# Last attention stage: squares of the queries folded onto 64 rows, output matmuls of the first four batches behind the first half only, queries ahead of scores in each fourth head

## The chip, the core and the metric

One core of a Trainium2 chip runs the whole program: four attention layers and four feed-forward layers over 8 batches of 128 tokens with 512 channels. TensorE (PE) multiplies matrices into PSUM; its weight loads are listed apart as PEld. VectorE (DVE), ScalarE (ACT) and GpSimd (POOL) do the elementwise work, SyncE (SP) starts the transfers. The engines run on their own and wait for one another through semaphores. The metric is the device time of one execution in microseconds.

## The reference

Only the last attention layer is touched. It attends from the 128 normed tokens of a batch to 256 positions (128 of a context, 128 of the tokens themselves), with 32 heads of queries and 8 heads of keys and values, each of 128 channels:

```
x = x + _L3_xattn_ref(_layernorm(x, axis=-1), ctx_4096, L3_xattn_Wq, ...)

def _L3_xattn_ref(latents, context, Wq, Wk, Wv, Wo, q_norm_w, k_norm_w):
    kv = jnp.concatenate([context, latents], axis=1)
    q = (latents @ Wq)...; k = (kv @ Wk)...; v = (kv @ Wv)...
    q = rms_norm(q, q_norm_w)
    k = rms_norm(k, k_norm_w)
    scores = jnp.einsum('bhgqd,bhkd->bhgqk', qg, k) * scale
    probs = jax.nn.softmax(scores.astype(jnp.float32), axis=-1)
    out = jnp.einsum('bhgqk,bhkd->bhgqd', probs, v)
    return out @ Wo
```

The `rms_norm` of a query needs the sum of the squares of its 128 channels. The kernel keeps queries turned (channels on the partitions, all 8 x 128 = 1024 tokens along the row), so that sum runs across partitions and is made on TensorE.

## The kernel before

`latent_attention_stage` is one block with a list of instructions for each engine, written out by hand. Within an engine they run in order. A loop over 32 heads h works in a skew: while head h's softmax weights are turned and applied, the scores of head h+1 and the queries of head h+2 are made, and a quarter of the next key and value head (`latent_part(h)`, there for h up to 26).

On PE one turn of the loop is: `transpose_weights(h, 0)` and `(h, 1)`, `scores(h+1, 0)` and `(h+1, 1)`, `queries(h+2, 0)`, `transpose_weights(h, 2)` and `(h, 3)`, `scores(h+1, 2)` and `(h+1, 3)`, `keys_and_values` (two tiles), `queries(h+2, 1)`, `weigh(h, 0)` and `(h, 1)` (weights times values), `squares_of_queries(h+2)`; then after an odd head `output` for 8 batches (two heads times their part of Wo), and last `turned_keys`. A "half" of the queries or of a head's output is 512 of the 1024 tokens, that is four batches.

- `queries_hi` (ACT) squares a half of the queries from PSUM into `q2` (L1236) and then copies it to `qt` (L1237). `squares_of_queries` (PE, L1102) waits for both squares and multiplies each of the eight 128 x 128 blocks of `q2` with a column of ones. `mean_squares` (DVE) takes the sums, and POOL raises them to -1/2 (L1011).
- `rest_of_queries` (DVE, L1350) and `rest_of_o` (DVE, L1377) take the low parts of the split numbers, after ACT's high parts (L1237, L1309).
- `output` multiplies `ot`, the weighed values. Before the first of the eight PE waits for `o_taken` of both halves of the odd head.
- `scores(h+1, t)` needs the turned keys of its key head (`rest_of_keys`, DVE L1344) and, for t of 2 and 3, that `exps` (ACT, L1250) has emptied the score tile of t - 2.
- Tiles of PE's results in `pa` go round four banks. `tile_of` makes a new tile wait until the tile four places earlier has been read. The order of the tiles in an odd head is queries, key-value tile 0, key-value tile 1, queries, squares, outputs, turned keys; in an even head the outputs are missing. A key-value tile is free when ACT's `keep_values` (L1231) has copied the values out of it, and in ACT's list that stands behind both copies of the head's output (L1309):

```
last = tiles[n - LATENT_RING]
if last[0] == "kv":
    pe.wait_ge(kept, kept_count[last])
```

POOL splits weights in two instructions each (L999, L1001), multiplies the softmax weights with their inverse sums (L1006), and makes the two roots (L1011, L1016).

Of the kernel before, what the change touches and what calls it, by code (L numbers as in the profile page):

```python
# [24 lines left out]
ALU = mybir.AluOpType  # L25
# [875 lines left out]
def latent_attention_stage(nc, x, ident, ctx_t, h_t, free_at, pieces_in, kq_norm_in):  # L901
# [5 lines left out]
    def at(offset, name, shape, dt=F32):  # L907
        return nc.alloc_sbuf_tensor_at(f"a3_{name}", shape, dt, offset=free_at + offset)
# [11 lines left out]
    raw = at(108 * KB, "raw", [P, 4, D])  # L920
    q2 = at(116 * KB, "q2", [P, NT])
    kn = at(120 * KB, "kn", [P, 2, 4, P])
# [3 lines left out]
    def next_at(name, shape):  # L926
        size = int(np.prod(shape[1:])) * 4
        place[0] += -(-size // 32) * 32
        return at(place[0] - -(-size // 32) * 32, name, shape)
# [3 lines left out]
    kss, kms, krs = (next_at(n, [P, 2, 4]) for n in ("kss", "kms", "krs"))  # L933
    ones, kw, kqw = next_at("ones", [P, 1]), next_at("kw", [P, 1]), next_at("kqw", [P, 2])
    space = next_at("space", [P, 11 * NB])
# [7 lines left out]
    raw_loaded = [st.sem(f"raw_loaded{n}") for n in range(4)]  # L943
    (kqw_loaded, const_set, kw_ready, split_own, split_done, a_ready, kv_copied, kept, q_hi, kt_hi, taken, squared, ss_ready, qsc_ready,
     ks_own, ks_ready, krs_ready, kn_ready, s_ready, shift_ready, exp_done, inv_ready, norm_done, t_ready, pt_done,
     o_ready, o_hi, o_taken, own, own_norm, h_ready, hp_ready, h_hi, h_lo) = (st.sem(n) for n in (
         "kqw_loaded const_set kw_ready split_own split_done a_ready kv_copied kept q_hi kt_hi taken squared ss_ready qsc_ready "
         "ks_own ks_ready krs_ready kn_ready s_ready shift_ready exp_done inv_ready norm_done t_ready pt_done "
# [17 lines left out]
    with nc.Block() as block:  # L966
# [11 lines left out]
        def _(pool):  # L978
# [40 lines left out]
            nc.gpsimd.memset(half[:, :], -0.5).then_inc(const_set, 1)  # L1019
            nc.gpsimd.memset(ones[:, :], 1.0).then_inc(const_set, 1)  # L1020
            split(("k", 0))
            split(("v", 0))
            pool.wait_ge(const_set, 2)
            norm.rstd_on_gpsimd(nc, pool)
# [32 lines left out]
        def _(pe):  # L1057
# [40 lines left out]
            def squares_of_queries(head):  # L1098
                out = tile_of(("ss", head))
                pe.wait_ge(squared, 2 * head + 2)  # L1100
                for b in range(NB):
                    ins = nc.tensor.matmul(out[:, b:b + 1], q2[:, b * P:(b + 1) * P], ones[:, :], start=True, stop=True)  # L1102
                ins.then_inc(a_ready, 1)
# [41 lines left out]

            def output(n, b):
                out = tile_of(("o", n, b))
                for i in range(2):
                    ins = mm3(nc, out, lambda p: ot[:, i, p, b * P:(b + 1) * P], lambda p: wo[:, i, p, :], i == 0, i == 1)
                ins.then_inc(a_ready, 1)  # L1150
# [15 lines left out]
            turned_keys(0, 3)  # L1166
            pe.wait_ge(const_set, 2)
            squares_of_queries(0)
# [10 lines left out]
            for h in range(H):  # L1179
                part = latent_part(h)  # L1180
                transpose_weights(h, 0)
                transpose_weights(h, 1)
                if h + 1 < H:
                    scores(h + 1, 0)
                    scores(h + 1, 1)
                if h + 2 < H:
                    queries(h + 2, 0)
# [19 lines left out]
                if h % 2:  # L1207
                    pe.wait_ge(split_done, split_count["o", h])
                    pe.wait_ge(o_taken, 2 * h + 2)
                for key in latent_outputs(h):  # L1210
# [5 lines left out]
        def _(act):  # L1216
# [16 lines left out]
            def queries_hi(head, half):  # L1233
                key, cols = ("q", head, half), slice(half * BANK, (half + 1) * BANK)
                act.wait_ge(a_ready, made_count[key])
                nc.scalar.activation(q2[:, cols], bank(key), ACT.Square).then_inc(squared, 1)  # L1236
                nc.scalar.activation(qt[:, HI, cols], bank(key), ACT.Copy).then_inc(q_hi, 1)  # L1237
# [78 lines left out]
        def _(dve):  # L1316
# [30 lines left out]
            def rest_of_queries(head, half):  # L1347
# [3 lines left out]
                                        ).then_inc(taken, 1)  # L1351

            def mean_squares(head):
                key = ("ss", head)
                dve.wait_ge(a_ready, made_count[key])
                nc.vector.tensor_scalar(qms[:, :], bank(key)[:, 0:NB], P * 1e-6, None, ALU.add).then_inc(ss_ready, 1)
                dve.wait_ge(ss_ready, head + 1)
                dve.sem_inc(taken, 1)
# [27 lines left out]

            dve.wait_ge(const_set, 2)
            norm.stats_on_vector(nc, Steps(dve, own_norm), x)
# [11 lines left out]
            for part in range(2, 4):  # L1400
# [4 lines left out]
                norm_keys(0, part)  # L1405
            rest_of_queries(0, 0)
            rest_of_queries(0, 1)
            rest_of_keys(0, 2)
# [7 lines left out]
            shifts(0, 3)  # L1416
            inverse(0, 1)
            rest_of_queries(1, 1)
            sum_keys(*latent_part(-1), 0)
# [4 lines left out]
            for h in range(H):  # L1424
# [15 lines left out]
                if part:  # L1440
                    sum_keys(*part, 0)
                    sum_keys(*part, 1)
                    norm_keys(*part)
                if h + 2 < H:
                    rest_of_queries(h + 2, 1)
                rest_of_o(h, 0)
# [1813 lines left out]
```

## Time and profile before

| What | Before |
| --- | --- |
| median of 3 runs | 3216.49 us (3211.46 to 3218.92) |
| the profiled execution, its own time | 3217.37 us |
| its span, first to last instruction | 3215.5 us |
| mean granted TensorE clock | 0.941 of full speed |
| PE busy | 2912.2 us, 91% of the span |
| DVE, ACT, POOL busy | 62%, 42%, 41% |
| the stage of the change | from about 2199 to 3100 us of the span |

Busy shares are means over all stages; what the change is worth is read from its stage alone, from who waits for whom there. PE's matmuls overlap in the pipeline, so the length of a group of them is best read from its start to the start of the next group.

### The profile page before, as it was taken

The numbers are of one execution on the slowest core, as the hardware profiler recorded it, in microseconds if no ns is written. First come the engines' busy times: TensorE is split into PE (matmuls) and PEld (weight loads), VectorE is DVE, ScalarE is ACT, GpSimd is POOL, SyncE is SP. The second block draws the span as 40 slices with busy tenths as digits, with TensorE's granted clock in tenths as the row PEclk, the third lists the DMA queues.
The fourth block names the chain that finished last, engine by engine and source line by source line (L and its number), as shares of the span: only waits on it lengthen the run. The fifth ranks groups of instructions, "written<-read, shape, count | busy, mean of one in ns | idle before, by whom it ended". The sixth has DMA issues, their size and how long they took to land. (4 is left out here: it accounts for less than half of the span.)

```text
span 3215.5 us, 44808 instructions
## 1 busy us (share of the span) xinstructions
PE 2912.2 (91%) x16404; PEld 2526.5 (79%) x16404; DVE 1977.6 (62%) x3545; ACT 1362.0 (42%) x3376; POOL 1328.4 (41%) x1180
## 2 busy tenths in 40 slices
PE   7999999999865778489999998998999999999967
PEld 6888888888753776377888887887999999999955
DVE  5777777777753555767988886335444444444453
ACT  4656556656511443123444443222444434444520
POOL 6555445554313551246555552002443434443430
PEclk9999999999967776699999999999999999999988
DMA  4122112221021000211111112100011101010000
GB/s 130 45 60 65 56 51 60 62 62 49 24 79 41 10 7 1 59 40 47 43 43 40 38 37 90 44 29 27 27 27 27 27 18 30 24 27 21 17 27 26
DMA packets 77816, 131.86 MB, mean 41 GB/s; under 512 B 10016, under 2 KB 23584, under 8 KB 77216
## 3 DMA queue, kind: packets, MB, share of 16 engines
q1 hardware_dynamic: 68096, 112.09, 11.7%
q10 hardware_dynamic: 9504, 16.91, 1.6%
q8 instruction: 133, 2.18, 0.3%
q14 instruction: 83, 0.68, 0.1%
HBM read 114.23 MB, written 14.75 MB: 40 GB/s over the span
## 5 line engine op out<-in xcount | busy, mean ns | idle before, releaser
L89 PE MATMUL a_pa<-a_wo,a_ot 128*128 128x512 f32 x2304 | 538.6, 391 | 10.3 <-issue 7.5
L89 PEld LDWEIGHTS a_pa<-a_wo,a_ot 128*128 128x128 f32 x2304 | 429.6, 188 | 105.9 <-issue 13.0
L359 DVE SCALAR_TENSOR_TENSOR a_nf_acc<-a_nf_t,a_nf_acc 128x512 f32<-128x512 bf16 (+1 forms) x462 | 402.5, 871 | 46.8 <-ACT a_nf_t L313 15.9
L313 ACT ACTIVATE a_nf_t<-a_nf_w,a_nf_shifts 128x512 bf16<-128x512 f32 (+1 forms) x495 | 321.8, 708 | 178.7 <-DVE a_nf_w L343 149.4
L89 PE MATMUL a_pa<-h_t,a_wqk 128*128 128x512 f32 x1536 | 373.7, 396 | 1.7 <-DVE h_t L770 1.7
L89 PEld LDWEIGHTS a_pa<-h_t,a_wqk 128*128 128x128 f32 x1536 | 282.3, 189 | 56.6 <-DVE h_t L770 1.9
L89 PE MATMUL a_pa<-a_wv,ctx_t 128*128 128x512 f32 x960 | 234.3, 403 | 38.6 <-POOL a_wv L1617 23.0
L89 PEld LDWEIGHTS a_pa<-a_wv,ctx_t 128*128 128x128 f32 x960 | 183.7, 194 | 78.2 <-POOL a_wv L1617 24.3
L89 PE MATMUL a_pa<-ctx_t,a_wqk 128*128 128x512 f32 x960 | 224.6, 390 | 1.2 <-POOL a_wqk L1617 1.0
L89 PEld LDWEIGHTS a_pa<-ctx_t,a_wqk 128*128 128x128 f32 x960 | 179.7, 188 | 39.6 <-POOL a_wqk L1617 2.4
L1006 POOL TENSOR_TENSOR a_prob<-a_prob,a_inv 128x512 f32<-128x512 f32 x128 | 130.6, 1042 | 182.5 <-DVE a_inv L1372 182.5
L89 PE MATMUL a_pa<-h_t,a_wq 128*128 128x512 f32 x768 | 186.6, 392 | 0.0
L1250 ACT ACTIVATE a_prob<-a_pscore,a_shift,a_qsc 128x256 f32<-128x256 f32 x256 | 141.2, 561 | 64.8 <-DVE a_shift L1366 64.6
L89 PEld LDWEIGHTS a_pa<-h_t,a_wq 128*128 128x128 f32 x768 | 140.6, 189 | 26.6
L1385 DVE TENSOR_TENSOR x<-a_pa,x 128x512 f32<-128x512 f32 x128 | 88.5, 692 | 97.0 <-PE a_pa L89 97.0
L119 POOL MEMSET a_space<- 128x8 f32 x4 | 0.4, 105 | 323.6 <-POOLq L83 323.3
L1824 ACT ACTIVATE a_prob<-a_pscore,a_shift 128x128 f32<-128x128 f32 x256 | 90.5, 369 | 100.7 <-DVE a_shift L1893 100.7
L89 PE MATMUL f_pg<-h_t,f_wt 128*128 128x512 f32 x528 | 124.3, 391 | 0.0
L706 ACT ACTIVATE a_prob<-a_prob,a_shift 128x128 f32<-128x128 f32 x256 | 99.8, 391 | 57.6 <-DVE a_shift L783 57.6
L1142 PEld LDWEIGHTS a_ptv<-a_pt,a_v 128*128 128x128 f32 x1024 | 119.1, 192 | 2.4
L527 POOL TENSOR_SCALAR a_wqk<-a_raw 128x512 fp32r<-128x512 f32 x64 | 52.6, 822 | 163.0 <-PE a_pa L89 163.0
L546 POOL TENSOR_TENSOR a_prob<-a_prob,a_inv 128x512 f32<-128x512 f32 x64 | 66.6, 1042 | 128.1 <-DVE a_inv L790 127.9
(358 smaller groups left out, 6188.1 us busy)
## 6 DMA issues: line engine op xcount, KB each, us to landing
a_raw<-in_a_w SPq DMA_DIRECT2D x288, 256.0 KB, 2.6
a_nf_w<-in_nf ACTq DMA_DIRECT2D x32, 256.0 KB, 2.7
nf_rounded<-a_nf_acc ACTq DMA_DIRECT2D x32, 256.0 KB, 2.0
f_rows<-nf_rounded SPq DMA_DIRECT2D x22, 256.0 KB, 2.9
ctx_kept<-ctx_t SPq DMA_DIRECT2D x1, 4096.0 KB, 16.2
ctx_t<-ctx_kept SPq DMA_DIRECT2D x1, 4096.0 KB, 14.3
f_cols<-nf_rounded SPq DMA_DIRECT2D x11, 256.0 KB, 3.8
a_ctx_raw<-in_ctxt SPq DMA_DIRECT2D x4, 512.0 KB, 6.5
```

What stands on the lines that cost most here:

```text
L89: ins = nc.tensor.matmul(out, lhs(a), rhs(b), start=first and i == 0, stop=last and i == 2)
L119: nc.gpsimd.memset(self.half, -0.5).then_inc(self.half_set, 1)
L313: self.nc.scalar.activation(self.t[:, m % NF4_RING, cols], self.w[:, p % 2, cols], ACT.Identity, bias=self.shifts[:, u - 2:u - 1], scale=s ...
L359: ins = nc.vector.scalar_tensor_tensor(acc, t, c, acc, inner, outer)
L527: nc.gpsimd.tensor_scalar(dst[:, HI], src, 1.0, 0.0, ALU.mult, ALU.add).then_inc(split_own, 1)
L546: nc.gpsimd.tensor_tensor(prob[:, bs, :], prob[:, bs, :], inv[:, bs, None].broadcast_to([P, 4, P]), ALU.mult).then_inc(norm_done, 1)
L706: ins = nc.scalar.activation(prob[:, b, :], prob[:, b, :], ACT.Exp, bias=shift[:, b:b + 1], accum_out=total[:, b:b + 1])
L1006: nc.gpsimd.tensor_tensor(prob[:, bs, :], prob[:, bs, :], inv[:, bs, None].broadcast_to([P, 2, 2 * P]), ALU.mult).then_inc(norm_done, 1)
L1142: ins = nc.tensor.matmul(ptv[:, t, i * P:(i + 1) * P], v[:, head // 4 % 2, b, s, :], pt[:, b // 2, col:col + P], start=s == 0, stop=s == 1)
L1250: ins = nc.scalar.activation(prob[:, b, :], pscore[:, t % 2, i * 2 * P:(i + 1) * 2 * P], ACT.Exp, bias=shift[:, b:b + 1], scale=qsc[:, b:b ...
L1385: nc.vector.tensor_tensor(x[:, b, :], bank(key), x[:, b, :], ALU.add).then_inc(taken, 1)
L1824: ins = nc.scalar.activation(prob[:, b, :], pscore[:, t, i * P:(i + 1) * P], ACT.Exp, bias=shift[:, b:b + 1], accum_out=total[:, b:b + 1])
```

## The change

Three edits, all in `latent_attention_stage`.

1. ACT no longer squares a half of the queries in one instruction over 128 rows, but in two over 64 rows each. Half 0 goes to rows 0 to 63 of `q2` and half 1 to rows 64 to 127, the two row halves of the channels side by side. A new DVE instruction (`fold_squares`) adds the two, so that 64 rows of sums remain for each half. PE then multiplies four blocks instead of eight, with two columns that are one on rows 0 to 63 and on rows 64 to 127.
2. `output` waits for itself: batches 0 to 3 for the first half of the odd head's output, batches 4 to 7 for the second.
3. In heads 3, 7, ..., 27 `queries(h+2, 0)` stands ahead of `scores(h+1, 0)` on PE. ACT's and DVE's lists keep their order.

```
-    q2 = at(116 * KB, "q2", [P, NT])
+    q2 = at(116 * KB, "q2", [P, 2, BANK])
...
-            nc.gpsimd.memset(ones[:, :], 1.0).then_inc(const_set, 1)
+            nc.gpsimd.memset(sides[:, :], 0.0).then_inc(const_set, 1)
+            for side in range(2):
+                pool.wait_ge(const_set, side + 2)
+                nc.gpsimd.memset(sides[64 * side:64 * side + 64, side:side + 1], 1.0).then_inc(const_set, 1)
+            pool.wait_ge(const_set, 4)
...
             def squares_of_queries(head):
                 out = tile_of(("ss", head))
-                pe.wait_ge(squared, 2 * head + 2)
-                for b in range(NB):
-                    ins = nc.tensor.matmul(out[:, b:b + 1], q2[:, b * P:(b + 1) * P], ones[:, :], start=True, stop=True)
+                pe.wait_ge(folded, head + 1)
+                for i in range(4):
+                    ins = nc.tensor.matmul(out[:, 2 * i:2 * i + 2], q2[:, 0, i * P:(i + 1) * P], sides[:, :],
+                                           start=True, stop=True)
...
             def output(n, b):
+                pe.wait_ge(o_taken, 4 * n + 3 + b // 4)
...
+                if h % 4 == 3 and h + 2 < H:
+                    queries(h + 2, 0)
                 if h + 1 < H:
                     scores(h + 1, 0)
                     scores(h + 1, 1)
-                if h + 2 < H:
+                if h % 4 != 3 and h + 2 < H:
                     queries(h + 2, 0)
...
                 if h % 2:
                     pe.wait_ge(split_done, split_count["o", h])
-                    pe.wait_ge(o_taken, 2 * h + 2)
...
-                nc.scalar.activation(q2[:, cols], bank(key), ACT.Square).then_inc(squared, 1)
+                for rows in range(2):
+                    nc.scalar.activation(q2[64 * half:64 * half + 64, rows, :], bank(key)[64 * rows:64 * rows + 64, :],
+                                         ACT.Square).then_inc(squared, 1)
                 nc.scalar.activation(qt[:, HI, cols], bank(key), ACT.Copy).then_inc(q_hi, 1)
...
+            def fold_squares(head):
+                dve.wait_ge(squared, 4 * head + 4)
+                nc.vector.tensor_tensor(q2[:, 0, :], q2[:, 0, :], q2[:, 1, :], ALU.add).then_inc(folded, 1)
...
                 if h + 2 < H:
+                    fold_squares(h + 2)
                     rest_of_queries(h + 2, 1)
                 rest_of_o(h, 0)
                 rest_of_o(h, 1)
```

In the order of the built program the third edit shows on PE at the end of head 2 and in head 3. `a_q` is the tile of the squares, `a_kn` the keys to be turned, `a_prob` the softmax weights, `a_pscore` the scores, `a_wq` the weights of the queries. Before:

```order
L1102 MATMUL a_pa<-a_ones,a_q_23066 128x1 x8
L1087 MATMUL a_pa<-ident,a_kn 128x128 x4
L1132 MATMUL a_ptv<-ident,a_prob 128x128 x8
L89 MATMUL a_pscore<-a_kt,a_qt 128x256 x12
L89 MATMUL a_pa<-h_t,a_wq 128x512 x12
```

After:

```order
L1106 MATMUL a_pa<-a_sides,a_q_23066 128x2 x4
L1091 MATMUL a_pa<-ident,a_kn 128x128 x4
L1137 MATMUL a_ptv<-ident,a_prob 128x128 x8
L89 MATMUL a_pa<-h_t,a_wq 128x512 x12
L89 MATMUL a_pscore<-a_kt,a_qt 128x256 x12
```

The twelve query matmuls and the twelve of the first two scores have changed places, and the eight one-column matmuls have become four of two columns.

On DVE the fold stands at the end of each head (head 2 here) between the norming of the keys and the rest of the queries' second half. Before:

```order
L1336 TENSOR_TENSOR a_kn<-a_kn,a_krs 128x512
L1350 TENSOR_TENSOR a_qt<-a_pa,a_qt 128x512
L1377 TENSOR_TENSOR a_ot<-a_ptv,a_ot 128x512 x2
L1356 TENSOR_SCALAR a_qms<-a_pa 128x8
L1344 SCALAR_TENSOR_TENSOR a_kt<-a_pa,a_kw,a_kt 128x4x128
```

After:

```order
L1345 TENSOR_TENSOR a_kn<-a_kn,a_krs 128x512
L1364 TENSOR_TENSOR a_q_23066<-a_q_23066 128x512
L1359 TENSOR_TENSOR a_qt<-a_pa,a_qt 128x512
L1392 TENSOR_TENSOR a_ot<-a_ptv,a_ot 128x512 x2
L1369 TENSOR_SCALAR a_qms<-a_pa 128x4x2
L1353 SCALAR_TENSOR_TENSOR a_kt<-a_pa,a_kw,a_kt 128x4x128
```

One 128 x 512 addition is new, and the rests of the queries and of the output stand behind it. For head 0, ahead of the loop, it stands between the rests of the two query halves, and the rests of the last two key tiles follow.

## Rows read from the trace of the kernel before

**Rows 1.** The page: busy time and share of the span by engine.

```profile
PE 2912.2 (91%) x16404; PEld 2526.5 (79%) x16404; DVE 1977.6 (62%) x3545; ACT 1362.0 (42%) x3376; POOL 1328.4 (41%) x1180
```

**Rows 2.** A stretch of nine heads: length, busy by engine, granted clock, DMA share, GB/s.

```profile
2400.00:2700.00 300.00, 297.93 (x2058) 274.85 (x2057) 131.57 (x264) 135.26 (x362) 129.42 (x123) 1.00 0.09 26
```

**Rows 3.** Groups of instructions, 2256 to 3090 us: busy us, mean ns, idle before.

```profile
L1142 PE MATMUL a_ptv<-a_pt,a_v 128*128 128x128 f32 x1024 | 119.5, 275 | 0.0
...
L1102 PE MATMUL a_pa<-a_ones,a_q 128*128 128x1 f32 x496 | 57.2, 245 | 0.0
...
L1231 ACT ACTIVATE a_v<-a_pa 128x256 f32<-128x256 f32 x56 | 18.5, 384 | 0.0
```

**Rows 4.** Timeline, end of odd head 11: start, us, engine, line [idle before].

```profile
2579.60 0.60 ACT L1236 ACTIVATE a_q<-a_pa 128x512 f32<-128x512 f32 x1 [2.09 <-PE a_pa L89]
...
2580.55 1.27 POOL L1001 TENSOR_TENSOR a_wq<-a_raw,a_wq 128x512 fp32r<-128x512 f32 x1
...
2582.97 1.84 PE L1102 MATMUL a_pa<-a_ones,a_q 128*128 128x1 f32 x16
2583.17 0.60 ACT L1309 ACTIVATE a_ot<-a_ptv 128x512 fp32r<-128x512 f32 x1 [1.19 <-PE a_ptv L1142]
2583.67 0.66 ACT L1231 ACTIVATE a_v<-a_pa 128x256 f32<-128x256 f32 x2
2583.80 0.69 DVE L1377 TENSOR_TENSOR a_ot<-a_ptv,a_ot 128x512 fp32r<-128x512 f32 x1 [1.09 <-ACT a_ot L1309]
...
2584.68 11.20 PE L89 MATMUL a_pa<-a_wo,a_ot 128*128 128x512 f32 x48
```

**Rows 5.** Waits, 2256 to 3090 us: us in total, times, longest.

```profile
PEld a_pscore L89 <- DVE a_kt L1344: 6.5, 7, 0.9
```

**Rows 6.** Timeline, head 30, which makes no queries.

```profile
3066.39 1.04 PE L1132 MATMUL a_ptv<-ident,a_prob 128*128 128x128 f32 x8
...
3067.80 0.20 ACT L1250 ACTIVATION_READ_ACCUMULATOR a_prob<-a_pscore,a_shift,a_qsc 128x1 f32 x1
...
3068.11 0.77 PEld L89 LDWEIGHTS a_pscore<-a_kt,a_qt 128*128 128x128 f32 x6 [0.92 <-issue]
...
3069.20 0.78 PEld L89 LDWEIGHTS a_pscore<-a_kt,a_qt 128*128 128x128 f32 x6 [0.32 <-issue]
```

**Rows 7.** Timeline, the last outputs of the stage.

```profile
3085.25 0.69 DVE L1377 TENSOR_TENSOR a_ot<-a_ptv,a_ot 128x512 fp32r<-128x512 f32 x1 [4.67 <-ACT a_ot L1309]
3086.41 0.60 ACT L1309 ACTIVATE a_ot<-a_ptv 128x512 fp32r<-128x512 f32 x1 [1.19 <-PE a_ptv L1142]
...
3087.83 11.17 PE L89 MATMUL a_pa<-a_wo,a_ot 128*128 128x512 f32 x48 [1.46 <-issue]
```

**Rows 8.** Timeline, first stage: a DVE product of two SBUF tiles beside POOL.

```profile
274.83 1.29 POOL L529 TENSOR_TENSOR a_wv<-a_raw,a_wv 128x512 fp32r<-128x512 f32 x1
275.04 1.64 DVE L343 TENSOR_TENSOR a_nf_w<-a_nf_w,a_nf_inv 128x512 f32<-128x512 f32 x1
276.09 1.06 POOL L527 TENSOR_SCALAR a_wqk<-a_raw 128x512 fp32r<-128x512 f32 x1
```

**Rows 9.** Timeline, ahead of the loop, head 0.

```profile
2245.50 1.86 PEld L1102 LDWEIGHTS a_pa<-a_ones,a_q 128*128 128x128 f32 x16
...
2245.55 1.27 POOL L1001 TENSOR_TENSOR a_wq<-a_raw,a_wq 128x512 fp32r<-128x512 f32 x1
...
2246.51 1.40 DVE L1344 SCALAR_TENSOR_TENSOR a_kt<-a_pa,a_kw,a_kt 128x512 fp32r<-128x512 f32 x2
...
2247.97 1.70 PE L89 MATMUL a_pscore<-a_kt,a_qt 128*128 128x256 f32 x12 [0.52 <-DVE a_kt L1344]
```

**Rows 10.** Timeline, ahead of the loop, head 1: the pause of turned keys.

```profile
2265.84 0.63 PE L1087 MATMUL a_pa<-ident,a_kn 128*128 128x128 f32 x4 [1.63 <-DVEq L1358]
```

**Rows 11.** Two windows behind that pause (columns of rows 2).

```profile
2267.00:2270.00 3.00, 3.00 (x17) 3.00 (x15) 1.60 (x3) 1.48 (x4) 2.36 (x3) 0.52 0.00 0
2270.00:2273.00 3.00, 3.00 (x14) 2.38 (x13) 1.03 (x3) 2.10 (x8) 0.54 (x1) 0.92 0.28 93
```

More of the change, by code:

```diff
@@ L933, in latent_attention_stage @@
     kss, kms, krs = (next_at(n, [P, 2, 4]) for n in ("kss", "kms", "krs"))
-    ones, kw, kqw = next_at("ones", [P, 1]), next_at("kw", [P, 1]), next_at("kqw", [P, 2])
+    sides, kw, kqw = next_at("sides", [P, 2]), next_at("kw", [P, 1]), next_at("kqw", [P, 2])
     space = next_at("space", [P, 11 * NB])
@@ L943, in latent_attention_stage @@
     raw_loaded = [st.sem(f"raw_loaded{n}") for n in range(4)]
-    (kqw_loaded, const_set, kw_ready, split_own, split_done, a_ready, kv_copied, kept, q_hi, kt_hi, taken, squared, ss_ready, qsc_ready,
+    (kqw_loaded, const_set, kw_ready, split_own, split_done, a_ready, kv_copied, kept, q_hi, kt_hi, taken, squared, ss_ready, folded, qsc_ready,
      ks_own, ks_ready, krs_ready, kn_ready, s_ready, shift_ready, exp_done, inv_ready, norm_done, t_ready, pt_done,
      o_ready, o_hi, o_taken, own, own_norm, h_ready, hp_ready, h_hi, h_lo) = (st.sem(n) for n in (
-         "kqw_loaded const_set kw_ready split_own split_done a_ready kv_copied kept q_hi kt_hi taken squared ss_ready qsc_ready "
+         "kqw_loaded const_set kw_ready split_own split_done a_ready kv_copied kept q_hi kt_hi taken squared ss_ready folded qsc_ready "
          "ks_own ks_ready krs_ready kn_ready s_ready shift_ready exp_done inv_ready norm_done t_ready pt_done "
@@ L1019, in _ @@
             nc.gpsimd.memset(half[:, :], -0.5).then_inc(const_set, 1)
-            nc.gpsimd.memset(ones[:, :], 1.0).then_inc(const_set, 1)
+            nc.gpsimd.memset(sides[:, :], 0.0).then_inc(const_set, 1)
[3 more added lines that the diff above has]
+            pool.wait_ge(const_set, 4)
             split(("k", 0))
             split(("v", 0))
-            pool.wait_ge(const_set, 2)
+            pool.wait_ge(const_set, 4)
             norm.rstd_on_gpsimd(nc, pool)
@@ L1166, in _ @@
             turned_keys(0, 3)
-            pe.wait_ge(const_set, 2)
+            pe.wait_ge(const_set, 4)
             squares_of_queries(0)
@@ L1355, in mean_squares @@
                 dve.wait_ge(a_ready, made_count[key])
-                nc.vector.tensor_scalar(qms[:, :], bank(key)[:, 0:NB], P * 1e-6, None, ALU.add).then_inc(ss_ready, 1)
+                nc.vector.tensor_scalar(qms[:, :].rearrange("p (s i) -> p i s", s=2),
+                                        bank(key)[:, 0:NB].rearrange("p (i s) -> p i s", s=2), P * 1e-6, None, ALU.add
+                                        ).then_inc(ss_ready, 1)
                 dve.wait_ge(ss_ready, head + 1)
@@ L1385, in add_output @@
                 nc.vector.tensor_tensor(x[:, b, :], bank(key), x[:, b, :], ALU.add).then_inc(taken, 1)
-            dve.wait_ge(const_set, 2)
+            dve.wait_ge(const_set, 4)
             norm.stats_on_vector(nc, Steps(dve, own_norm), x)
@@ L1406, in _ @@
             rest_of_queries(0, 0)
+            fold_squares(0)
             rest_of_queries(0, 1)
@@ L1417, in _ @@
             inverse(0, 1)
+            fold_squares(1)
             rest_of_queries(1, 1)
```

## The prediction

> **What bounds the kernel now.** I read the busy shares first, then the stage of the change in windows, then the groups of its instructions, then who waits for whom in it, and last the timeline of single heads. PE is busy for 91% of the span [rows 1]. In the loop over heads it is the bound without any doubt: of 300 us it works 297.9, at the full 2.4 GHz, while DVE, ACT and POOL work 44%, 45% and 43% of it [rows 2]. So a microsecond of PE work that goes saves a microsecond, as long as what PE does next is ready. The reader should look in the timeline for that: what comes ready just behind the work that is removed.
>
> **Edit 1, what it removes.** A head's squares are 16 records on PE (eight matmuls of two), from 2582.97 to the next group at 2584.68: 1.71 us [rows 4]. Eight records are left. With two columns instead of one their price is between that of one column, 57.2 us / 496 = 0.115 us busy, and that of 128 columns, 119.5 / 1024 = 0.117 us [rows 3]; I take the first, so 0.86 us goes per head.
>
> **What is late then.** The output matmuls behind the squares of an odd head (the turned keys in an even one) take the bank that key-value tile 0 held, and wait until ACT has kept its values. ACT does that after its copy of the output's second half: the copy starts at 2583.17, the keeping at 2583.67, and it lasts 0.38 [rows 3, 4]. It ends at 2584.05. From ACT's end to PE's next weight load it takes 0.11 us (3067.80 + 0.20 to 3068.11 [rows 6]), so PE goes on at 2584.16, 1.19 us behind the start of the squares. Now that is hidden under the 1.71 us; then it is not. Of 0.86 us a head saves 0.50 (PE's own start is some hundredths behind the load). The 27 heads 0 to 26 have such tiles: 27 x 0.50 = **13.5 us**. Heads 27 and 29 have none and save 0.86 each. In head 28 the second pair of transposes comes about 0.86 + 0.4 us behind the start of the squares and wants the output's second half, which DVE ends 0.83 + 0.69 = 1.52 behind it [rows 4]: 0.3 is waited, 0.55 saved. Together **2.3 us**.
>
> **What it adds.** ACT squares half the rows, 512 columns as before. No row has such a square; the nearest is the 0.60 us of the whole one [rows 4], and I take that for each half, with the next start 0.50 behind (as 2583.17 to 2583.67). Bounds: nothing (if rows counted, both cost one) and 1.2 us each. The fold is a DVE addition of two SBUF tiles; its bounds are 0.69 us, as of a subtraction of that size [rows 4], and 1.64, as of a product of two SBUF tiles that begins while POOL works [rows 8]. That product ends 0.55 us behind POOL's instruction (274.83 + 1.29 to 276.68), and POOL's next is the one held up (1.06 us). I take the second, because POOL subtracts weights just then: the second square ends at 2579.60 + 0.50 + 0.60 = 2580.70, POOL works from 2580.55 to 2581.82 [rows 4], so the fold ends at 2582.37. PE wants it at about 2582.9: hidden by the 3.4 us of `weigh`, with 0.5 us to spare. With squares of 1.2 us it would be some 2582.6, still in time. Behind the fold in DVE's list stand the rest of the queries, 0.69, and of the output's first half, 0.69: ready at 2583.75, a microsecond later than now, and PE's outputs want it at 2584.16. The longer squares also delay ACT's exps by half a microsecond, under six microseconds of key-value matmuls. These additions cost nothing.
>
> **Edit 2.** In odd heads PE waits today for the second half, ready at 2583.80 + 0.69 = 2584.49 [rows 4], hidden by 0.2 us. With edit 1 alone that would leave 0.14 us of the saving in an odd head; edit 2 lets the 0.50 above stand. It earns something of its own once: the last outputs of the stage start at 3087.83, just behind the second half's rest. PE is free 0.20 us before ACT's copy at 3086.41 (as 2582.97 to 2583.17 [rows 4]), and the first half is ready at 3085.25 + 0.69 = 3085.94 [rows 7]. They start at 3086.21: **1.6 us** earlier. The second half comes in 1.5 us and four batches of outputs cover 5.6.
>
> **Edit 3.** In heads 3 to 27 the scores wait 0.93 us for the turned keys, 6.5 us in seven heads [rows 5]. Queries ahead hide that. But the same queries now stand between scores 1 and the next transposes, and they hide something there: scores 2 need the exps of scores 0. Head 30 shows it, since it makes no queries: behind two scores and the transposes PE's loads pause 0.92 us until the exps' end at 3068.00, and 0.32 once more for scores 3 [rows 6]. ACT and DVE keep their lists, exps ahead of squares, so the new order runs as head 30 does. 7 x (1.24 - 0.93) = **2.2 us lost**.
>
> **Ahead of the loop.** Here nothing hides the fold of head 0. PE loads the first squares at 2245.50, 0.11 us behind ACT's second square, as above. Then that square ends 0.50 later, at 2245.89, POOL subtracts until 2245.55 + 1.27 = 2246.82, and the fold ends at 2247.37. The rest of the queries (0.69, some 0.08 overlapped) and the two key rests of 1.40 us, now begun at 2246.51, follow; the scores start at some 2249.4 instead of 2247.97 [rows 9]: **1.4 us lost**. Bound below: without waiting for POOL 0.6. PE is idle for nearly 3 of 4 us there. In head 1's pause of 1.63 us behind its squares the granted clock fell to 1.2 GHz soon after [rows 10, 11]: 3 x 0.48 + 3 x 0.08 = 1.7 us of work lost. I expect the same here once more: **1.7 us lost**, or nothing. Head 1 itself gains nothing, its turned keys wait for something else. The extra memsets lie ahead of the first weights.
>
> **The sum.** - 13.5 - 2.3 - 1.6 + 2.2 + 1.4 + 1.7 = - 12.1 us. The profiled execution took 3217.4 us, 0.9 above the median of the three, so 3205.3, and I say 3205 us. 0.2% or 6.4 us is about what a measurement of this kernel can tell from no change.
>
> **The rivals.** *The pause of edit 3 does not come.* Then edit 3 earns its 6.5 and the time is 3205.3 - 8.7 = 3196.6. Exps that end a microsecond sooner would do it; nothing in head 30 delays them that is missing in the others. *The kept values do not hold PE*: 27 x 0.36 more, 3195.6. It would need `keep_values` to end sooner; all its inputs are old by then, but ACT's list puts it behind the output's copy, and that waits for the end of `weigh`.
>
> *PE's clock falls at the new pauses.* A fall like that one [rows 11] costs 1.7 us. If it comes in each of the seven fourth heads, with 1.24 us of pauses, that is 11.9 us and the time 3217, no change; seven falls are the point from which this decides. If it comes at the 27 short pauses too, 34 x 1.7 = 58 us, 3263, slower. Against it: the clock stays full over nine heads [rows 2], though each has 1.71 us of one-column matmuls and seven heads of the loop a 0.93 us pause [rows 5]; afterwards the squares and their pause make 1.2 us. The Trainium skill speaks for it: TensorE: Matmul & The Clock Gate, section "A second HAM failure mode: psum-queue depth-cycling", says that small idle times of the engine between groups of matmuls, where they are frequent enough, make the clock go back and forth between its two levels. By that the time is the 3263; no row of the loop bears it out so far.
>
> *Edit 1 does not do what it says*, because the fold comes so late that the squares wait as long as they were shortened: it would have to end 1 us later than I have it. Where POOL's splits of queries, keys and values stand in a row (six heads) DVE could lose to each of them; in the one such place shown it is served behind the first [rows 8]. All heads at once: 3219.
>
> **How the numbers follow.** My forecast, 3201 to 3210: 0.64. Edit 3 without its pause 0.07, kept values without effect 0.05: both faster. The clock in the fourth heads 0.09, no change; in all heads 0.03, slower. The late fold 0.04, half of it the same and half slower. For 0.08 I have no name; 0.04 faster, 0.02 the same, 0.02 slower. Faster 0.80, the same 0.13, slower 0.07. The range from 3195 to 3213 takes in the two faster rivals and, above, a few falls of the clock.
>
> **What would show it.** Squares of 8 records; from their start to the outputs or turned keys 1.2 us, with ACT's L1231 of before as what is waited for (0.86 would make the second rival right, 1.7 the last). A fold that takes over a microsecond in most heads. No more wait for turned keys in the fourth heads, and loads that pause there for scores 2 and 3, 1.2 us together. Last outputs 1.6 us nearer to the weighing. The first scores of head 0 some 1.4 us later, with a fall of the clock. I am wrong if the clock in the loop is below 2.4 GHz, or if PE waits for the fold.

## The result, and the profile after

The changed kernel takes 3205.45 us (median of 10 runs, 3201.63 to 3211.44) beside 3216.80 us for the kernel before (10 runs): 11.35 us less, ratio 0.9967, 95% interval 0.9957 to 0.9977. The forecast was 3205. The profiled execution took 3203.63 us, its span is 3201.8 us, 13.7 shorter than before. The page's busy shares, which answer to [rows 1]:

```profile
PE 2892.1 (90%) x16148; PEld 2504.7 (78%) x16148; DVE 2011.8 (63%) x3577; ACT 1402.5 (44%) x3440; POOL 1332.1 (42%) x1182
```

PE has 256 records less (four matmuls of two records in each of 32 heads), DVE 32 instructions and ACT 64 instructions more. Heads are counted by turns of the loop, as in the prediction: the squares at the end of turn h are those of the queries of head h + 2. The "fourth heads" are 3, 7, ..., 27. The groups of the stage (2190 to 3100 us: busy us, mean ns, idle before) tell what the new instructions cost:

```profile
L1106 PE MATMUL a_pa<-a_sides,a_q 128*128 128x2 f32 x256 | 30.6, 241 | 2.1 <-DVE a_q L1364 2.1
...
L1364 DVE TENSOR_TENSOR a_q<-a_q 128x512 f32<-128x512 f32 x32 | 45.2, 1413 | 28.7 <-ACT a_q L1244 28.7
...
L1244 ACT ACTIVATE a_q<-a_pa 64x512 f32<-64x512 f32 x128 | 75.7, 591 | 64.0 <-PE a_pa L89 62.3
```

A matmul of two columns is as long as one of one column was (241 and 245 ns). A square of 64 rows is as long as one of 128 rows was (0.59 and 0.60 us). The fold has a mean of 1.41 us: 1.52 or 1.53 in every head from 0 to 26, and 0.69 in heads 27 to 29. The two ahead of the loop take 1.33 and 0.69.

The end of an odd head in the timeline, which answers to [rows 4] (start, us, engine, line, idle before):

```profile
2577.33 1.27 POOL L1001 TENSOR_TENSOR a_wq<-a_raw,a_wq 128x512 fp32r<-128x512 f32 x1
...
2577.63 1.52 DVE L1364 TENSOR_TENSOR a_q<-a_q 128x512 f32<-128x512 f32 x1 [0.86 <-ACT a_q L1244]
...
2579.76 0.95 PE L1106 MATMUL a_pa<-a_sides,a_q 128*128 128x2 f32 x8
2579.96 0.60 ACT L1318 ACTIVATE a_ot<-a_ptv 128x512 fp32r<-128x512 f32 x1 [1.19 <-PE a_ptv L1147]
2580.45 0.66 ACT L1238 ACTIVATE a_v<-a_pa 128x256 f32<-128x256 f32 x2
...
2580.95 0.30 PEld L89 LDWEIGHTS a_pa<-a_wo,a_ot 128*128 128x128 f32 x2 [0.32 <-issue]
2580.98 0.47 PE L89 MATMUL a_pa<-a_wo,a_ot 128*128 128x512 f32 x1 [0.27 <-ACT a_v L1238]
```

The fold begins beside POOL's subtraction, ends 0.55 us behind it (2577.33 + 1.27 = 2578.60; 2577.63 + 1.52 = 2579.15), and still lies 0.6 us ahead of the squares. From the squares to the outputs it is 1.22 us instead of 1.71, and PE waits there for the kept values. The waits of the stage (us in total, times, longest) say that this is so in all of heads 0 to 26: 13 times ahead of outputs, and 14 times ahead of turned keys, where it is 1.13 us from the squares to the keys.

```profile
PE a_pscore L89 <- ACT a_prob L1259: 5.7, 8, 0.7
PE a_pa L89 <- ACT a_v L1238: 3.4, 13, 0.3
...
PE a_pa L1091 <- ACT a_v L1238: 2.4, 14, 0.2
```

The first of these lines is edit 3's. Eight times (seven fourth heads and head 30) the scores now wait for exps, where [rows 5] had 6.5 us of waiting for turned keys. A fourth head in the weight loads of PE:

```profile
2562.39 1.61 PEld L89 LDWEIGHTS a_pscore<-a_kt,a_qt 128*128 128x128 f32 x12
2563.95 0.90 PEld L1137 LDWEIGHTS a_ptv<-ident,a_prob 128*128 128x128 f32 x8
2565.77 0.78 PEld L89 LDWEIGHTS a_pscore<-a_kt,a_qt 128*128 128x128 f32 x6 [0.92 <-issue]
2566.86 0.78 PEld L89 LDWEIGHTS a_pscore<-a_kt,a_qt 128*128 128x128 f32 x6 [0.32 <-issue]
```

Both pauses, 0.92 and 0.32 us, are those of head 30 in [rows 6], to the hundredth. From the first transposes to the key-value matmuls the head takes 8.69 us where it took 8.32.

Ahead of the loop, beside [rows 9]:

```profile
2245.97 1.26 POOL L1001 TENSOR_TENSOR a_wq<-a_raw,a_wq 128x512 fp32r<-128x512 f32 x1
...
2246.45 1.33 DVE L1364 TENSOR_TENSOR a_q<-a_q 128x512 f32<-128x512 f32 x1 [1.41 <-ACT a_q L1244]
...
2247.89 0.97 PEld L1106 LDWEIGHTS a_pa<-a_sides,a_q 128*128 128x128 f32 x8 [2.09 <-issue]
...
2249.75 1.36 PE L89 MATMUL a_pscore<-a_kt,a_qt 128*128 128x256 f32 x6 [0.80 <-DVE a_kt L1353]
```

The keys turned just ahead begin 0.42 us later than before (2245.01, before 2244.59), so the scores, which start 1.78 us later (2249.75 instead of 2247.97), lost 1.36. The granted clock in windows (the first of the last three columns; 1.00 is 2.4 GHz), for head 0, for the place of the fall in [rows 11], and for the loop:

```profile
2250.00:2253.00 3.00, 3.00 (x14) 2.85 (x14) 1.47 (x3) 0.88 (x3) 2.92 (x3) 0.52 0.00 0
2253.00:2256.00 3.00, 3.00 (x15) 2.46 (x14) 0.60 (x3) 1.73 (x7) 2.92 (x4) 0.91 0.26 87
...
2270.00:2273.00 3.00, 3.00 (x23) 2.78 (x22) 2.46 (x4) 1.65 (x4) 2.54 (x3) 1.00 0.00 0
2280.00:3040.00 760.00, 747.50 (x5070) 685.12 (x5070) 370.85 (x707) 389.20 (x995) 333.43 (x312) 1.00 0.08 25
```

The fall at head 0 came. The one at head 1 is gone, though the pause ahead of it has grown to 2.53 us. In the 760 us of the loop the clock is 2.4 GHz throughout.

Head 27, a fourth head without key-value work, shows a wait that the forecast did not have:

```profile
3002.91 1.21 ACT L1244 ACTIVATE a_q<-a_pa 64x512 f32<-64x512 f32 x2
...
3004.15 0.69 DVE L1364 TENSOR_TENSOR a_q<-a_q 128x512 f32<-128x512 f32 x1 [1.05 <-ACT a_q L1244]
...
3004.96 0.97 PEld L1106 LDWEIGHTS a_pa<-a_sides,a_q 128*128 128x128 f32 x8 [0.41 <-issue]
...
3005.38 1.28 DVE L1392 TENSOR_TENSOR a_ot<-a_ptv,a_ot 128x512 fp32r<-128x512 f32 x2
...
3006.13 0.53 PEld L89 LDWEIGHTS a_pa<-a_wo,a_ot 128*128 128x128 f32 x3 [0.20 <-issue]
```

Its squares come so late on ACT, behind late exps, that PE's loads wait 0.41 us for the fold. The rest of the output's first half stands behind the fold in DVE's list, so it is late too: it starts at 3005.38, lasts some 0.7 us, and PE's outputs start only 1.17 us behind the squares, where head 29 takes 0.81. And the last outputs of the stage, beside [rows 7]:

```profile
3073.37 0.69 DVE L1392 TENSOR_TENSOR a_ot<-a_ptv,a_ot 128x512 fp32r<-128x512 f32 x1 [4.67 <-ACT a_ot L1318]
3074.22 1.46 PEld L89 LDWEIGHTS a_pa<-a_wo,a_ot 128*128 128x128 f32 x7
```

They start 3.53 us behind the start of the weighing (3070.72), before 5.23.

### The profile page after: what moved, and what is told of

Its sections match the earlier page's. It is cut to its first block and busy times, and to the rows that moved or that the text cites. A ratio compares the mean times of both kernels' runs of the same rounds, so it can differ in the third digit from the quotient of the medians.

```text
span 3201.8 us, 44507 instructions
## 1 busy us (share of the span) xinstructions
PE 2892.1 (90%) x16148; PEld 2504.7 (78%) x16148; DVE 2011.8 (63%) x3577; ACT 1402.5 (44%) x3440; POOL 1332.1 (42%) x1182
## 6 DMA issues: line engine op xcount, KB each, us to landing
ctx_t<-ctx_kept SPq DMA_DIRECT2D x1, 4096.0 KB, 13.9
```

## The experiments

The code ahead of this stage is the same in all kernels, and yet executions differ there by several us: the first turned keys of the stage started at 2211.0 to 2219.7 us in the twelve profiles. So the sizes below are intervals inside a profile. "The interval" is the one from the squares of the queries of head 1 (the last ahead of the loop) to those of head 30 (at the end of turn 28): 779.01 us before, 765.34 in the changed kernel. Each ratio is to the kernel before, run on the same chip, with its 95% interval. Each kernel has one profile. The ratios of neighbouring kernels often overlap; where they do, it is the interval that tells them apart.

**Edit 3 undone.**

```
-                if h % 4 == 3 and h + 2 < H:
-                    queries(h + 2, 0)
...
-                if h % 4 != 3 and h + 2 < H:
+                if h + 2 < H:
                     queries(h + 2, 0)
```

> The changed kernel, with queries and scores of each fourth head in the old order. Theory (edit 3 costs more than it earns): from the first transposes to the key-value matmuls a fourth head takes 8.32 us as in the kernel before, not the 8.69 of the changed kernel; the wait of the scores for the turned keys is there again (some 0.93 us, in seven heads) and the two pauses of the loads of 0.92 and 0.32 us are gone. Seven times 0.37 and the head 27's squares no longer late: 3 us faster than the changed kernel, ratio to the kernel before about 0.9958. Rival (edit 3 pays): 6.5 us slower than the changed kernel, ratio 0.9987.

Ratio 0.9944 (0.9932 to 0.9957), median 3200.59 us. The interval is 761.93 us, 3.41 less than in the changed kernel: seven times 0.37, and 0.77 in head 27, whose squares and outputs no longer wait (0.41 and 0.36). The loads of a fourth head:

```profile
2560.98 1.49 PEld L89 LDWEIGHTS a_pscore<-a_kt,a_qt 128*128 128x128 f32 x12 [0.93 <-DVE a_kt L1351]
...
2566.03 1.49 PEld L89 LDWEIGHTS a_pscore<-a_kt,a_qt 128*128 128x128 f32 x12
```

There is one pause of 0.93 us for the keys, and none for the exps. Edit 3 costs more than it earns; the rival, that edit 3 pays, is out.

**Edit 3 alone**, on the kernel before (the same lines added there).

> The kernel before with only the third edit: queries ahead of the scores in each fourth head. Theory (the twelve query matmuls hide the exps in one place and the turning of the keys in the other; squares do not matter for it): the wait of 0.93 us for turned keys is gone, the loads pause 0.92 and 0.32 us for scores 2 and 3, the fourth head takes 8.6 to 8.7 us from the first transposes to the key-value matmuls instead of 8.32; 2 to 3 us slower than the kernel before, 0.1%, not to be told from no change by the time. Rival (without the longer squares of edit 1 the exps come in time): no pauses, 6.5 us faster.

The time of the one run is 3217.21 us, which alone decides nothing. The fourth heads take 8.70 us, the interval is 781.55, 2.5 longer than before, and the wait is the same to the tenth as in the changed kernel (9.9 us, 16 times):

```profile
PEld a_pscore L89 <- issue: 9.9, 16, 0.9
```

So the pauses come from edit 3 alone, and need nothing of edit 1.

**Edit 2 undone.**

```
             def output(n, b):
-                pe.wait_ge(o_taken, 4 * n + 3 + b // 4)
...
                     pe.wait_ge(split_done, split_count["o", h])
+                    pe.wait_ge(o_taken, 2 * h + 2)
```

> The changed kernel, in which all output matmuls wait again for both halves of the odd head's output. Theory (edit 2 lets the saving of edit 1 stand in odd heads, and earns 1.7 us by itself at the end of the stage): from the squares to the outputs 1.6 us in odd heads instead of 1.22, 13 times 0.37, some 0.5 more in head 29, and 5.2 us instead of 3.5 from the last weighing to the last outputs; 7 us slower than the changed kernel, ratio to the kernel before about 0.9989. Rival (edit 2 matters only at the end): 1.7 us slower, ratio 0.9972.

Ratio 0.9991 (0.9980 to 1.0001), median 3214.19 us: by the time not to be told from the kernel before. In odd heads it is 1.62 us from squares to outputs, and what PE waits for has changed:

```profile
PE a_pa L89 <- DVE a_ot L1392: 8.7, 13, 0.7
```

The interval is 771.10 us, 5.8 more; head 29 adds 0.8 and the last outputs 1.7: 8.2 us in sum, more than half of what the change earns. The rival, that edit 2 matters only at the end, is out. Of edit 1's saving in an odd head 0.09 us would be left (1.71 - 1.62); the forecast had 0.14.

**Values kept early.** ACT is idle for 1.19 us between its two copies of the output. Here it keeps the values there.

```
                 for t in range(2):
+                    if part and t:
+                        keep_values(*part, 0)
+                        keep_values(*part, 1)
                     act.wait_ge(o_ready, 2 * h + t + 1)
...
                 if part:
-                    keep_values(*part, 0)
-                    keep_values(*part, 1)
```

> The changed kernel, with ACT keeping its two value tiles between its copies of the first and the second half of a head's output, not behind both. Theory (only the kept values hold PE behind the shorter squares): from the squares to the next group 0.85 us or a little more in all heads from 0 to 26, where the changed kernel takes 1.13 and 1.22; 27 times 0.3 is 8 to 9 us, time some 3196.5, ratio to the kernel before about 0.994. Rival A (in odd heads the first half of the output is ready no sooner): the gain is in even heads alone, 14 times 0.28, 4 us. Rival B (the fold ends too late): no change, the squares wait themselves.

Ratio 0.9925 (0.9914 to 0.9937), median 3192.43 us. All 27 heads from 0 to 26 now take 0.81 us from the squares to the next group, and the interval is 755.97 us, 9.4 less. Its odd head:

```profile
2568.96 0.66 ACT L1238 ACTIVATE a_v<-a_pa 128x256 f32<-128x256 f32 x2
...
2570.05 0.95 PE L1106 MATMUL a_pa<-a_sides,a_q 128*128 128x2 f32 x8
...
2570.86 0.96 PE L89 MATMUL a_pa<-a_wo,a_ot 128*128 128x512 f32 x3
```

So in these heads the kept values alone held PE; both rivals are out.

**Queries in two parts.** Half of the queries are twelve matmuls, four groups of three. A fourth head now makes two groups ahead of the scores and two behind them.

```
+            def queries(head, half, first=0, last=DC):
...
-                    queries(h + 2, 0)
+                    queries(h + 2, 0, 0, 2)
                 if h + 1 < H:
                     scores(h + 1, 0)
                     scores(h + 1, 1)
-                if h % 4 != 3 and h + 2 < H:
-                    queries(h + 2, 0)
+                if h + 2 < H:
+                    queries(h + 2, 0, 2 if h % 4 == 3 else 0, DC)
```

> The changed kernel, in which the queries of a fourth head are made in two parts, the first six matmuls ahead of scores 0 and 1, the other six behind them. Theory (the same twelve matmuls hide two things: in one place the turning of the keys, in the other the exps of the scores before): six of them, some 1.4 us, are enough in either place; both the 0.93 us wait for turned keys and the pauses of 0.92 and 0.32 us are gone, and the fourth head takes some 7.4 us from the first transposes to the key-value matmuls, where the changed kernel takes 8.69; 7 times 1.3 is 9 us, time some 3196, ratio to the kernel before about 0.994. Rival (exps need the whole length of the queries): half of the pauses stays, some 4 us faster, ratio 0.9955.

Ratio 0.9943 (0.9931 to 0.9954), median 3197.98 us; the interval is 762.06 us, 3.3 less, nearer to the rival's 4 than to the theory's 9. The theory failed in half: the wait for the keys is gone, but the exps are still late, with pauses of 0.60 and 0.32 us. The rival's reason, that exps need the whole length of the queries, is not the cause either, as the timeline of a fourth head and the next run show:

```profile
2562.20 1.29 POOL L1001 TENSOR_TENSOR a_wo<-a_raw,a_wo 128x512 fp32r<-128x512 f32 x1
2562.27 1.23 DVE L1383 SCALAR_TENSOR_TENSOR a_shift<-a_top,a_qsc 128x2 f32<-128x2 f32 x1
...
2564.85 0.77 PEld L89 LDWEIGHTS a_pscore<-a_kt,a_qt 128*128 128x128 f32 x6 [0.60 <-issue]
```

A DVE instruction on two columns (the shift that the exps subtract), 0.16 us elsewhere, lasts 1.23 and ends with POOL's subtraction (2562.27 + 1.23 = 2563.50; 2562.20 + 1.29 = 2563.49). The exps wait for it.

**POOL's split later**, on the kernel with the queries in two parts.

```
-                split(("o", h))
+                if h % 4 != 3 or h == H - 1:
+                    split(("o", h))
                 if h + 1 < H:
                     for t in range(4):
+                        if h % 4 == 3 and t == 2:
+                            split(("o", h))
                         norm_weights(h + 1, t)
```

> The kernel with the queries of a fourth head in two parts, in which GpSimd makes the split of the output weights of heads 3, 7, ..., 27 between its second and third multiplication of softmax weights instead of ahead of all four. Theory (what is left of the pauses, 0.60 and 0.32 us, comes from a small DVE instruction with two operands in SBUF, the shifts of scores 0, which took 1.23 us and ended with GpSimd's subtraction of weights, where it takes 0.16 us beside an idle GpSimd): the shifts take about 0.16 us, the exps start some 1.0 us sooner, both pauses go, and the fourth head takes 7.4 to 7.5 us from the first transposes to the key-value matmuls instead of 8.37; 7 times 0.92 is 6 us less than before this edit, time some 3192, ratio to the kernel before about 0.992. Rival (the exps wait for their scores and the reduction, GpSimd is only there by chance): the pauses stay, ratio 0.994 as before this edit.

Ratio 0.9932 (0.9919 to 0.9944), median 3194.80 us. The same places in the timeline:

```profile
2552.19 0.16 DVE L1386 SCALAR_TENSOR_TENSOR a_shift<-a_top,a_qsc 128x2 f32<-128x2 f32 x1
...
2554.15 1.50 PEld L89 LDWEIGHTS a_pscore<-a_kt,a_qt 128*128 128x128 f32 x12
```

The shifts are short, both pauses are gone, the fourth heads take 7.40 us. The mechanism is shown, and the rival is out. But the interval, 758.80 us, is only 3.3 less, not 6. Six heads gained 1.0 each, and head 27 lost 2.5. POOL's later split meets the next shifts in every fourth head. In the others key-value matmuls cover that; head 27 has none between its scores and the weighing:

```profile
2983.15 1.28 POOL L1001 TENSOR_TENSOR a_wo<-a_raw,a_wo 128x512 fp32r<-128x512 f32 x1
2983.23 1.22 DVE L1386 SCALAR_TENSOR_TENSOR a_shift<-a_top,a_qsc 128x2 f32<-128x2 f32 x1
...
2988.88 1.10 PE L1111 MATMUL a_pa<-a_sides,a_q 128*128 128x2 f32 x8 [1.25 <-DVE a_q L1369]
```

So exps, squares and fold are late one behind the other. PE waits 1.25 us for the fold, and goes on at half the clock, as the window shows:

```profile
2990.00:2993.00 3.00, 2.95 (x7) 2.40 (x8) 0.64 (x3) 0.00 (x0) 2.92 (x3) 0.50 0.18 23
```

From the weighing to the squares it takes 4.98 us instead of 3.92, and the outputs take 12.4 instead of 11.0.

**Both**: values kept early, queries in two parts, POOL's split later.

> The same kernel, and ACT keeps its two value tiles between the two copies of the head's output. Theory (the two waits lie in different places of a head, so that their savings add): 9.4 us less for the kept values, as that edit alone gave between the squares of head 1 and of head 30, and 6 + 3.3 us for the fourth heads; from the squares of head 1 to those of head 30 some 746 to 747 us, where the changed kernel takes 765.3; time some 3185, ratio to the kernel before about 0.990. Rival (one wait hides behind the other, above all in fourth heads): 4 us or more of it missing, 751 us.

Ratio 0.9916 (0.9903 to 0.9929), median 3189.97 us, interval 750.93 us. Some 4 us of the theory's saving are missing, as the rival said, but not by one wait hiding behind the other: 2.5 are head 27's again, and in heads 3, 7, ..., 23 the outputs come 1.13 us behind the squares instead of 0.81, as DVE is late:

```profile
2565.65 1.10 DVE L1351 TENSOR_TENSOR a_kn<-a_kn,a_krs 128x512 f32<-128x512 f32 x1 [1.13 <-POOL a_krs L1016]
2566.30 1.58 POOL L1001 TENSOR_TENSOR a_wq<-a_raw,a_wq 128x512 fp32r<-128x512 f32 x1
...
2566.68 1.75 DVE L1370 TENSOR_TENSOR a_q<-a_q 128x512 f32<-128x512 f32 x1
```

DVE and POOL lengthen each other's instructions by turns: the key product takes 1.10 us, POOL's subtraction 1.58 instead of 1.27, and the fold 1.75. Two further runs took these two apart.

**Head 27 excepted.** The two conditions of POOL's list become `h % 4 != 3 or h >= 27` and `h % 4 == 3 and h < 27 and t == 2`.

> The kernel with kept values early, divided queries and GpSimd's later split, with head 27 excepted from that later split. Theory (in head 27, which has no key-value work behind its scores, the later split held up the softmax weights: the weighing took 4.99 instead of 3.92 us, the clock fell behind it and the outputs took 12.6 instead of 11.0): weighing and outputs of head 27 are as short as before, and the granted clock is 1.00 there; 2.5 us less, 748.4 us between the squares of head 1 and of head 30 instead of 750.9; time some 3187, ratio to the kernel before about 0.991. Rival (the fall of the clock there comes from something else, as the short pauses of the whole loop): the outputs of head 27 still take over 12 us, 1.1 us less at most.

Ratio 0.9914 (0.9899 to 0.9930), median 3187.62 us, interval 748.24 us, 2.7 less. The clock is 1.00 there, the outputs take 11.0 us:

```profile
2988.95 11.15 PE L89 MATMUL a_pa<-a_wo,a_ot 128*128 128x512 f32 x48
```

With the pause the fall is gone, and the rival is out; this is one profile without the pause beside two with it. What the expectation says of the softmax weights is only half of it: the rows above show that the shifts were late first, and all the rest follows from them.

**DVE's order changed** as well: the rest of the output's first half ahead of the rest of the queries.

```
                 if h + 2 < H:
                     fold_squares(h + 2)
-                    rest_of_queries(h + 2, 1)
                 rest_of_o(h, 0)
+                if h + 2 < H:
+                    rest_of_queries(h + 2, 1)
                 rest_of_o(h, 1)
```

> The same kernel, in which VectorE takes the rest of the output's first half ahead of the rest of the queries' second half. Theory (in heads 3, 7, ..., 23 VectorE comes late out of three meetings with GpSimd, its fold ends only 0.18 us ahead of the squares, and the outputs wait for the output's first half, 1.13 us behind the squares' start instead of 0.81): 0.81 there, six times 0.3 is 1.8 us less, some 746.7 us between the squares of head 1 and of head 30; no difference that the time can show beside the run without this edit. Rival (the outputs wait there for the kept values): no change of the 1.13.

Median 3182.39 us, ratio 0.9899 (0.9884 to 0.9914), the lowest of all, though its 95% interval meets those of the two runs before it; the interval in the profile is 746.74 us, 1.5 less. The outputs follow 0.84 us behind the squares:

```profile
2563.74 0.98 PE L1111 MATMUL a_pa<-a_sides,a_q 128*128 128x2 f32 x8
...
2564.58 0.96 PE L89 MATMUL a_pa<-a_wo,a_ot 128*128 128x512 f32 x3
```

In the 760 us of the loop PE works 758.69, where it worked 747.50 in the changed kernel: 1.3 us of waiting are left there. The rival, a wait for the kept values, is out. The 5 us between the medians of the last two runs are more than the 1.5 of the interval. In their profiles 6.2 us of the difference lie ahead of the first turned keys (2217.2 and 2211.0), in code that is the same; so those 5 us are not credited to the edit.

**Head 0 in the old way.** Its squares are eight matmuls with one column, without a fold; all other heads as in the changed kernel.

```
             def squares_of_queries(head):
...
+                if head == 0:
+                    pe.wait_ge(squared, 2)
+                    for b in range(NB):
+                        ins = nc.tensor.matmul(out[:, b:b + 1], q2[:, b // 4, b % 4 * P:(b % 4 + 1) * P], ones[:, :],
+                                               start=True, stop=True)
...
```

> The changed kernel, in which the squares of head 0 alone are made in the old way, eight matmuls with one column and no fold; all other heads as in the changed kernel. Theory (the wait for the fold ahead of the loop draws forward the fall of the clock that the kernel before had at head 1, so that it is one fall in either): from the first matmul of the turned keys of head 0 to its scores some 2 us less; no fall of the granted clock there, but one behind the pause of head 1; in sum 0.4 us less from there to the squares of head 2 than in the changed kernel, within what the time can tell. Rival (falls come for themselves and the changed kernel's was caused by the fold): no fall at all ahead of the loop, 3 us less.

Median 3201.81 us, ratio 0.9951 (0.9939 to 0.9963), not to be told from the changed kernel's 0.9967. The scores of head 0 are no longer late, the clock is 1.00 at head 0, and at head 1, behind a pause of 2.52 us, the fall is back:

```profile
2266.00:2269.00 3.00, 3.00 (x18) 3.00 (x19) 0.75 (x1) 1.77 (x3) 2.92 (x3) 0.62 0.00 0
2269.00:2272.00 3.00, 3.00 (x16) 2.70 (x15) 1.71 (x4) 1.79 (x7) 0.54 (x1) 0.81 0.32 87
```

From the turned keys of head 0 to the squares of head 2 it takes 42.7 us, the changed kernel 43.9. Of these 1.2 us the wait for the fold is 1.36; the fall costs 1.40 in the changed kernel (0.91 + 0.66 - 0.17 in scores, queries, scores) and 1.56 here (0.44 in transposes, 1.12 in scores). So it is one fall, earlier or later. All twelve profiles agree: the nine kernels with head 0's fold have one fall at head 0 and none at head 1, and the three without it (the kernel before, edit 3 alone, and this one) have one at head 1 and none at head 0. The expectation's 0.4 was added up wrongly, as it left out the wait; the rival's 3 us did not come.

## Why the prediction was right, and where it was not

The time came within 1 us of the forecast's 3205, for the most part by the mechanism that it named. Term by term, in us, in the profile:

| Term | Forecast | Measured |
| --- | --- | --- |
| squares of heads 0 to 26 | -13.5 | -14.6 |
| heads 27 to 29 | -2.3 | -1.5 |
| last outputs | -1.6 | -1.7 |
| edit 3 | +2.2 | +2.6 |
| head 0's fold | +1.4 | +1.4 |
| clock ahead of the loop | +1.7 | -0.1 |
| sum | -12.1 | -13.9 |

From the turned keys of head 0 to the last outputs the profile is 14.0 us shorter (829.24 us instead of 843.24). The span says -13.7, as those keys begin 0.4 us later than before.

- *The kept values as what is late next* is right for heads 0 to 26, and the experiment that moves them shows that nothing else was late there. PE went on 1.22 us behind the squares in odd heads, forecast 1.19, and 1.13 in even ones: whole turns of the loop are 0.52 and 0.56 us shorter, instead of 0.50.
- *The cost of the fold* is right in the bound chosen: 1.52 us in heads 0 to 26, ending 0.55 us behind POOL's instruction, hidden by the weighing. The rival of a fold that is held by several splits of POOL in a row did not come: the six heads that have them show the same 1.52. The Trainium skill says in SBUF — State Buffer, section "Who interferes with whom", that a VectorE instruction with two inputs in SBUF contends with a GpSimd instruction that reads SBUF, and that who comes first decides. The trace agrees: 1.52 us when it comes second, 0.69 in head 27, where it comes between two of POOL's multiplications, of which the second then takes 1.57 us instead of 1.04.
- *Squares of half the rows* cost as whole ones, as taken.
- *Edit 3* is right as a loss, and the run without it and the run with it alone show it. Its rival, exps that come in time, is out.
- *Edit 2* is right in both places: it lets edit 1's saving stand in odd heads, and brings the last outputs 1.7 us forward.
- *The clock at the new pauses* was the rival that could have turned the result. It did not come: there are 27 pauses of 0.3 us and seven of 1.24 in 760 us, and the clock stays at 2.4 GHz. The going back and forth that the Trainium skill tells of in TensorE: Matmul & The Clock Gate, section "A second HAM failure mode: psum-queue depth-cycling", is not seen in the loop of any kernel here. Two experiments had one fall in the loop, at head 27, behind its pause of 1.25 us.

Two terms missed, and the table shows two more that were too small: the squares by 1.1 us and edit 3 by 0.4.

- *Clock ahead of the loop, "1.7 us lost"*: the fall at head 0 came, but it took the place of the one at head 1, which the sum kept. It cost 1.40 us, and the one at head 1 had cost 1.54. The term should have been about nothing. The run with the old head 0 shows it: there the fall is at head 1 again.
- *Heads 27 and 29 "save 0.86 each"*: head 29 does (0.90), head 27 saves 0.13, and head 28 0.47 instead of 0.55. In head 27 no key-value matmuls cover the exps that edit 3 made late, so ACT's squares come late, and with them the fold and the output's first half: waits of 0.41 and 0.36 us. The forecast had those six microseconds of cover as its reason for "these additions cost nothing" and did not ask which heads lack it. A PE that waits for the fold was its own sign of being wrong; inside the loop it came in this one head. With edit 3 undone head 27 has neither wait.

These errors offset one another: the clock (1.8 us) and the squares (1.1) made the forecast too slow, heads 27 to 29 (0.8) and edit 3 (0.4) made it too fast. The profiled execution was also 1.8 us below the median of its kernel. That the median lies so near the forecast is in part chance.

## What to carry to other kernels

When work is taken from the engine that bounds, look in the trace for what comes ready just behind it: here 0.9 us removed from PE gave 0.52 to 0.56, and moving one copy on an idle engine gave most of the rest, 0.3 to 0.4. A block of work that hides one wait may already hide another where it stands. Half of it in each place can do for both, but then ask what else the second wait hangs on. Where a cover is the reason for a cost of nothing, list the iterations that lack it.

## What the runs showed of the chip that was not expected

- A DVE instruction of two columns with both operands in SBUF is held as long as a large one: 1.23 instead of 0.16 us beside POOL's subtraction. It also goes the other way: POOL's subtraction took 1.58 instead of 1.27 us behind a DVE product. One such meeting of two engines that are idle half of the time cost PE 1.0 us in a head (8.39 and 7.40 us with queries in two parts).
- The same pause does not always bring a fall of the clock. Behind 2.5 us of idle PE at head 1 the clock fell in one kernel and stayed in the other, which had had a fall some 15 us earlier; 1.24 us in two pieces never did it in fourth heads, while a wait of 1.25 us and a short one behind it did in head 27. What decides is left open.
- In six of the twelve profiled executions, the changed kernel's among them, the clock fell also ahead of the first queries (the key-value matmuls of the tokens took some 13.2 us instead of 11.62), whatever the kernel; it makes 1.6 us of the noise between executions.
